# Keeping 13 of 33 FFN weight tiles from their range scan, making a norm's bias on GpSimd, and new instruction orders

## The chip, the cores and the metric

The kernel runs on the 8 cores of one Trainium2 chip. Every core runs the same program on its own share of the tokens, and no core waits for another. The time of a run is device microseconds of the slowest core.

## What is computed

One gated transformer block in float32, on x of 2 x 1024 tokens of width 512:

```python
xn = layernorm(x)                                  # without gain and shift
s = attention(xn, w_qkv, w_o, ...)                 # 16 query heads, 4 key/value heads of 128
#   q, k = layernorm(q) * g + b, then rope; causal softmax(q k / sqrt(128)) v; times w_o
g = silu(ffn(xn, wq_gate, s_gate, wq_up, s_up, wq_down, s_down))
#   ffn: W = (wq - 128) * scale; down(silu(gate(xn)) * up(xn)), 512 -> 1408 -> 512, wq are int32
return x + s * g
```

The FFN weights come as int32 numbers. The kernel multiplies in a float32 format whose products are exact only to some bits, so most operands are split into a high and a low part, each product in three passes. Integers in a narrow range need no low part, and the kernel looks at the weights to see whether they are narrow.

## The kernel before

Each core holds 256 query tokens of one of the two batches and all 1024 tokens of that batch for keys and values. Weights come in tiles of 128 x 512 (256 KB). The FFN has 33 tiles: two of gate and up and one of down for each of 11 hidden chunks (`FFN_TILES`).

The program of each engine is a list of steps written out by hand as a text (`PE_ORDER`, `ACT_ORDER`, `DVE_ORDER`, `POOL_ORDER`, `SP_ORDER`), and each step waits on semaphores. An engine works its list strictly in order, so a step that waits holds up all that stand behind it. The names in the lists, with the engine:

- `x`, `kvw`, `rope`, `norms`, `scan`, `w` on SP: loads of token block, key/value weights, rope tables, norm gains, a pair of tiles for the scan, and a weight tile for use.
- `xstat`, `xrstd`, `xnorm` (DVE, POOL, DVE): layernorm of one block of 128 tokens; `xturn` (PE) transposes it, `xhi` (ACT) and `xlo` (DVE) split it. `K`, `V` (PE): keys and values of a block, 12 matmuls each. `vhi`, `vlo`: their split.
- `stat` (DVE), `rstd` (POOL), `nbias` (DVE), `norm` (ACT): layernorm of keys or queries, rows 0 to 7 keys and 8 to 15 queries. `tables` (DVE) makes the rope tables from the loaded gains, `cross` (POOL) and `rot` (DVE) apply them, `turn` (PE), `hi`, `lo` transpose and split.
- `scan` on ACT: the squares of a pair of tiles, less a centre of 32, summed per partition. When all 17 scans are done, `judge` (DVE) and `count` (PE) find whether any weight is wide, `wide` (DVE) stores it, and PE and DVE read it into a register and branch: in the narrow case the low weights (`flo`) are left out.
- `whi`: ACT turns a loaded weight tile to its high part. `gu0` to `gu10`, `down0` to `down10` (PE): the FFN. `silu`, `hhi`, `hlo`: its middle. `Q`, `S`, `T`, `PV`, `L`, `O` (PE): queries, scores, transposed weights, their product with the values, the spread of the sums, and the output product. `least` (DVE), `exp` (ACT), `thi`, `tlo`, `linv`, `a`: the softmax. `g0`, `g1` (ACT, line 614): the silu of the gate, once for each of two token tiles, between the exponentials.

A scanned pair goes into one of three ring places of the tensor `scan` (`SCAN_RING`), and its squares are written over it; the tile is fetched a second time into one of 7 places of `w_raw`, or, once all `K` and `V` are done, one of 8 of `kv_raw`:

```python
if n >= SCAN_RING:
    sp.wait_ge(scanned, n - SCAN_RING + 1)      # line 440, SP
act.activation(here.bitcast(F32), here, ACT.Square, bias=..., accum_out=squares[:, n:n + 1])   # line 559
```

Of the kernel before, what the change touches and what calls it, by code (L numbers as in the profile page):

```python
# [73 lines left out]
W_USES = [sum(W_SLOT[j] == W_SLOT[i] for j in range(i + 1)) for i in range(len(W_TILES))]  # L74
# [14 lines left out]
xturn0 xturn1 xturn2 K0 K1 V0 K2 xturn3 V1 xturn4 V2 V3 V4 xturn5 K3 xturn6 turn0 K4 V5 xturn7 V6 turn1 K5 turn2 turn3  # L89
K6 K7 V7 count0 turn4 gu0 gu1 gu2 gu3 down0 down1 gu4 turn5 turn6 down2 down3 gu5 gu6 Q0.0 Q0.1 down4 down5 gu7 gu8  # L90
gu9 down6 turn7 turn8 gu10 down7 down8 turn9 S0.0.0 S0.1.0 S0.2.0 S0.3.0 down9 S0.4.0 S0.4.1 S0.5.0 S0.5.1 S0.6.0
T0.0.0 T0.0.1 S0.6.1 S0.7.0 S0.7.1 Q1.0 T0.0.2 T0.0.3 Q1.1 PV0.0.0 T0.1.0 L0 T0.1.1 PV0.0.1 PV0.0.2 PV0.0.3 down10
T0.1.2 T0.1.3 L1 PV0.1.0 PV0.1.1 T0.1.4 T0.1.5 PV0.1.2 PV0.1.3 turn10 T0.1.6 PV0.1.4 PV0.1.5 T0.1.7 S1.0.0 S1.1.0
# [11 lines left out]
kvhi0 kvhi1 xhi0 kvhi2 kvhi3 kvhi4 kvhi5 xhi1 kvhi6 xhi2 kvhi7 vhi0 norm0.0 norm0.1 norm1.0 norm1.1 xhi3 scan0 vhi1  # L105
scan1 xhi4 norm2.0 norm2.1 scan2 vhi2 scan3 scan4 whi0 vhi3 vhi4 xhi5 scan5 scan6 xhi6 scan7 hi0 whi1 norm3.0 norm3.1
whi2 scan8 vhi5 xhi7 scan9 scan10 vhi6 norm4.0 norm4.1 scan11 scan12 hi1 hi2 hi3 scan13 norm5.0 norm5.1 whi3 scan14
scan15 scan16 whi4 norm6.0 whi5 vhi7 norm6.1 norm7.0 norm7.1 whi6 whi7 whi8 silu0 silu1 whi9 hhi0 whi10 hi4 hhi1 whi11
silu2 silu3 whi12 whi13 hhi2 hhi3 whi14 whi15 whi16 whi17 whi18 whi19 whi20 whi21 whi22 whi23 silu4 silu5 hi5 hi6 hhi4
hhi5 whi24 whi25 whi26 whi27 whi28 whi29 whi30 norm8.0 norm8.1 silu6 norm9.0 norm9.1 hhi6 whi31 silu7 silu8 whi32  # L110
whi33 whi34 hhi7 hhi8 hi7 hi8 whi35 whi36 silu9 silu10 hi9 hhi9 exp0.0 hhi10 whi37 whi38 whi39 exp0.1 exp0.2 exp0.3
whi40 exp0.4 exp0.5 thi0.0.0 thi0.0.1 whi41 whi42 exp0.6 exp0.7 thi0.0.2 thi0.0.3 thi0.1.0 norm10.0 norm10.1 thi0.1.1
inverse0 thi0.1.2 thi0.1.3 norm11.0 norm11.1 thi0.1.4 thi0.1.5 inverse1 whi43 hi10 thi0.1.6 whi44 ahi0 exp1.0 thi0.1.7
whi45 ahi1 exp1.1 exp1.2 whi46 exp1.3 hi11 g0 thi1.0.0 thi1.0.1 whi47 whi48 whi49 whi50 exp1.4 exp1.5 exp1.6 thi1.0.2
exp1.7 thi1.0.3 norm12.0 thi1.1.0 thi1.1.1 norm12.1 thi1.1.2 inverse2 inverse3 norm13.0 norm13.1 thi1.1.3 thi1.1.4
ahi2 thi1.1.5 hi12 thi1.1.6 whi51 whi52 thi1.1.7 whi53 exp2.0 exp2.1 ahi3 hi13 whi54 exp2.2 exp2.3 thi2.0.0 thi2.0.1
whi55 whi56 exp2.4 exp2.5 exp2.6 whi57 whi58 exp2.7 thi2.0.2 thi2.0.3 norm14.0 thi2.1.0 norm14.1 thi2.1.1 thi2.1.2
inverse4 norm15.0 norm15.1 thi2.1.3 inverse5 thi2.1.4 hi14 thi2.1.5 whi59 whi60 whi61 thi2.1.6 exp3.0 hi15 thi2.1.7
# [6 lines left out]
nbias0 vlo0 xnorm4 nbias1 tables0 stat2 xlo3 xstat5 nbias2 xstat6 tables1 tables2 xlo4 xnorm5 vlo1 vlo2 xnorm6 vlo3
rot0 stat3 vlo4 xstat7 nbias3 xlo5 lo0 xnorm7 stat4 xlo6 rot1 nbias4 xlo7 rot2 vlo5 rot3 stat5 vlo6 lo1 lo2 nbias5
stat6 rot4 stat7 nbias6 judge0 lo3 wide0 nbias7 scale0 vlo7 flo0 flo1 flo2 flo3 flo4 flo5 flo6 flo7 flo8 rot5 flo9
mul0 mul1 rot6 lo4 flo10 flo11 mul2 mul3 tables3 tables4 flo12 flo13 flo14 mul4 flo15 flo20 flo21 lo5 flo22 flo23 mul5
tables5 flo24 flo25 stat8 stat9 nbias8 lo6 flo26 nbias9 mul6 flo27 rot7 flo28 flo29 flo30 rot8 flo31 mul7 mul8 rot9
# [894 lines left out]
```

## Time and profile before

| | |
|---|---|
| median of 3 runs | 238.01 us (234.8 to 248.74) |
| the profiled execution | 235.81 us, its slowest core's span 233.7 us |
| spans of the 8 cores | 229.4 to 233.7 us |
| busy share: PE, weight load, DVE, ACT, POOL | 92%, 78%, 70%, 74%, 66% |
| HBM read | 31.99 MB, 139 GB/s over the span |

Busy shares are means over stages that differ. A PE that is called busy need not run at its full rate, since matmuls overlap and their ends are modelled; how many matmuls stand in a stretch tells more.

### The profile page before, as it was taken

To read this page: it belongs to the slowest core of one execution; us is meant where nothing else is said; L and a number is where in the kernel's file an instruction comes from. 1 tells how busy PE (TensorE), PEld (TensorE's weight loads), DVE (VectorE), ACT (ScalarE), POOL (GpSimd) and SP (SyncE) were. 2 spreads that over 40 slices of the span, in tenths; PEclk is the share of its full clock that TensorE was granted. 3 is DMA by queue.
4 is the path that set the end of the run, shared out by engine and by line. 5 is a ranking of instruction groups with operands and counts; after the bars stand their busy time and mean duration, and the time that the engine had idled before them with its cause. 6 is when DMAs were issued, how large, how long until landed. Compare 5 with 4: busy or idle time off the path is not lost.

```text
span 233.7 us, 3964 instructions; the slowest of 8 cores (229.4 to 233.7 us)
## 1 busy us (share of the span) xinstructions
PE 215.9 (92%) x1190; PEld 182.8 (78%) x1190; DVE 163.9 (70%) x460; ACT 171.8 (74%) x369; POOL 153.7 (66%) x173
## 2 busy tenths in 40 slices
PE   7599998898979989999899999989999999999990
PEld 7588876686859978987788888877878897888880
DVE  3678799999955506678566884868766689965432
ACT  2564599889998969868985849799647797797440
POOL 4386059593985596695796776858883785481840
PEclk9889999999988999999999999999999999999998
DMA  5998989967999595762300601423006071000102
GB/s 151 286 311 52 293 275 278 289 216 213 299 240 329 174 279 193 149 214 77 105 0 0 209 19 48 132 61 123 0 0 178 5 204 67 3 1 0 48 7 91
DMA packets 18025, 32.83 MB, mean 141 GB/s; under 512 B 2000, under 2 KB 2640, under 8 KB 18000
## 3 DMA queue, kind: packets, MB, share of 16 engines
q1 hardware_dynamic: 18000, 32.53, 49.0%
q8 instruction: 12, 0.20, 0.4%
q14 instruction: 13, 0.11, 0.1%
HBM read 31.99 MB, written 0.52 MB: 139 GB/s over the span
## 4 chain that ended last, share of the span: by engine, by line
PE 47%; DMA 20%; ACT 13%; DVE 5%; SPq 5%; issue 4%; POOL 3%; ACTq 0%; POOLq 0%; DVEq 0%
PE work L930 9%; PE work L896 8%; PE y_ps L943 6%; PE work L847 6%; PE work L908 5%; PE work L869 5%; DMA scan<-in_wu 5%; DMA scan<-in_wd 4%; DMA scan<-in_wg 3%; PE y_ps L947 3%; ACT pbuf L621 3%; DMA kv_raw<-in_wu 3%; DMA xin<-in_x 2%; ACT scan L559 2%; DMA w_raw<-in_wg 2%
## 5 line engine op out<-in xcount | busy, mean ns | idle before, releaser
L526 POOL TENSOR_TENSOR w_low<-w_raw,w_high 128x512 fp32r<-128x512 f32 x32 | 41.6, 1327 | 11.6 <-ACT w_high L595 11.6
L780 DVE TENSOR_TENSOR pT<-work,pT 128x512 fp32r<-128x512 f32 (+3 forms) x48 | 25.6, 552 | 15.7 <-ACT pT L628 15.6
L836 PE MATMUL work<-kv_high,xT 128*128 128x512 f32 x128 | 34.9, 405 | 1.3 <-DVE xq L697 1.3
L628 ACT CAST pT<-work 128x512 fp32r<-128x512 f32 (+3 forms) x48 | 22.1, 481 | 14.8 <-PE work L908 14.6
L930 PE MATMUL work<-pT,values 128*128 128x512 f32 (+3 forms) x144 | 31.7, 355 | 0.0
L896 PE MATMUL work<-keys,q 128*128 128x512 f32 (+3 forms) x144 | 29.2, 348 | 0.0
L836 PEld LDWEIGHTS work<-kv_high,xT 128*128 128x128 f32 x128 | 23.9, 193 | 6.4 <-DVE xq L697 1.7
L621 ACT ACTIVATE pbuf<-pbuf,least 128x128 f32<-128x128 f32 (+7 forms) x32 | 24.7, 773 | 4.0 <-DVE least L773 3.8
L572 ACT ACTIVATE rot<-work,nbias,rstd 128x128 f32<-128x128 f32 x64 | 24.3, 467 | 2.8 <-DVE nbias L718 2.8
L930 PEld LDWEIGHTS work<-pT,values 128*128 128x128 f32 x144 | 23.4, 189 | 3.1 <-DVE scaled_by L787 0.4
L896 PEld LDWEIGHTS work<-keys,q 128*128 128x128 f32 x144 | 22.5, 189 | 2.4 <-DVE least L773 0.2
L559 ACT ACTIVATE scan<-scan,minus_center 128x1024 f32<-128x1024 int32 (+1 forms) x17 | 19.3, 1135 | 5.0 <-DMA scan<-in_wu 3.3
L908 PE MATMUL work<-ident,pbuf 128*128 128x128 f32 x144 | 21.3, 275 | 1.6 <-ACT pbuf L621 1.6
L908 PEld LDWEIGHTS work<-ident,pbuf 128*128 128x128 f32 x144 | 16.8, 140 | 5.2 <-issue 1.4
L773 DVE CUSTOM_DVE_ANT_0 pbuf<-work,hide 128x512 f32<-128x512 f32 (+3 forms) x32 | 17.8, 569 | 4.0 <-PE work L896 4.0
L595 ACT CAST w_high<-w_raw 128x512 fp32r<-128x512 f32 x32 | 18.8, 621 | 1.3 <-DMA w_raw<-in_wo 1.2
L727 DVE TENSOR_TENSOR rot<-rot,twist 128x512 f32<-128x512 f32 x16 | 18.1, 1131 | 1.8 <-POOL twist L522 1.3
L506 POOL TENSOR_TENSOR rstd<-veps,minus_half 128x4 f32<-128x4 f32 x16 | 17.0, 1062 | 1.3
L708 DVE BATCH_NORM_STATS2 stats<-work 128x6 f32<-128x128 f32 x64 | 14.2, 284 | 4.7 <-PE work L847 3.3
L836 PE MATMUL work<-kv_low,xT 128*128 128x512 f32 x64 | 17.5, 395 | 0.0
L847 PE MATMUL work<-w_high,xq 128*128 128x512 f32 x64 | 17.4, 396 | 0.0
L504 POOL TENSOR_TENSOR veps<-moments,eps_col 128x4 f32<-128x4 f32 x16 | 3.9, 243 | 19.8 <-DVE moments L713 19.8
(108 smaller groups left out, 480.0 us busy)
## 6 DMA issues: line engine op xcount, KB each, us to landing
w_raw<-in_wq SPq DMA_DIRECT2D x16, 256.0 KB, 3.9
w_raw<-in_wo SPq DMA_DIRECT2D x16, 256.0 KB, 4.0
scan<-in_wg SPq DMA_DIRECT2D x11, 256.0 KB, 4.8
scan<-in_wu SPq DMA_DIRECT2D x11, 256.0 KB, 5.4
scan<-in_wd SPq DMA_DIRECT2D x11, 256.0 KB, 4.6
xin<-in_x SPq DMA_DIRECT2D x8, 256.0 KB, 6.1
kv_raw<-in_wkv SPq DMA_DIRECT2D x8, 256.0 KB, 7.1
w_raw<-in_wg SPq DMA_DIRECT2D x6, 256.0 KB, 6.1
```

Source lines behind the costliest of these rows:

```text
L526: pool.tensor_tensor(w_place(i, "low"), w_place(i, "raw"), w_place(i, "high"), ALU.subtract).then_inc(w_low_done, 1)
L559: act.activation(here.bitcast(F32), here, ACT.Square, bias=minus_center[:, :], scale=1.0, accum_out=squares[:, n:n + 1]).then_inc(scanned, 1)
L572: last = act.activation(rot[:, r % ROT_RING, h * D:(h + 1) * D], src[:, h * D:(h + 1) * D], ACT.Identity, bias=nbias[:, r % 2, h:h + 1], s ...
L595: act.copy(w_place(i, "high"), w_place(i, "raw")).then_inc(w_high_done, 1)
L621: act.activation(here, here, ACT.Exp, bias=least[:, n, last:last + 1], scale=-1.0, accum_out=lsum[:, n:n + 1]).then_inc(exp_done, 1)
L628: act.copy(pT[:, n % PT_RING, 0, 0:width], t_ps[:, n % T_RING, 0:width]).then_inc(p_high_done, 1)
L780: dve.tensor_tensor(pT[:, n % PT_RING, 1, 0:width], t_ps[:, n % T_RING, 0:width], pT[:, n % PT_RING, 0, 0:width], ALU.subtract).then_inc(p ...
L836: last = pe.matmul(here, xT[:, n % XT_RING, xp, c, :], (kv_high, kv_low)[wp][:, of, c, :], start=c == 0 and xp == wp == 0, stop=c == KC - ...
L847: last = pe.matmul(here, xq[:, xp, c, tile * P:(tile + 1) * P], w_part(i, wp), start=c == 0 and xp == wp == 0, stop=c == KC - 1 and xp == 1)
L896: last = pe.matmul(here[:, 0:width], q[:, (k * TILES + tile) % Q_RING, qp, unit].rearrange("p h n -> p (h n)"), keys[:, k, kp, first:first ...
L908: last = pe.transpose(t_ps[:, n % T_RING, at * P:(at + 1) * P], weights(k, u, j, 1), ident[:, :])
L930: last = pe.matmul(a_ps[:, QUAD * P - width:], values[:, j, vp, k * D:(k + 1) * D], pT[:, n % PT_RING, pp, 0:width], start=j == 0 and vp = ...
```

## The change

Seven tiles (0 to 6) go straight to their places in `w_raw`; ACT scans them there, with the squares written to the places of `w_high`, and then uses them. Twenty tiles (13 to 32) go through the ring as before and are fetched again later. Six tiles (7 to 12) go through the ring last and stay there: their squares are written to `gate`, and `whi` reads the ring. On SP, `w7` to `w12` and four `scan` steps are gone. ACT's `whi` of a slot tile waits for its scan; the kept scans wait for each other.

`nbias` leaves DVE: `stat` ends with one more DVE instruction (minus the mean, after a wait for the moments), and POOL's `rstd` multiplies it by the inverse deviation. All five lists are new.

```diff
-SCANS = [FFN_TILES[i:i + 2] for i in range(0, len(FFN_TILES), 2)]
+IN_PLACE = W_RING
+KEPT = 2 * SCAN_RING
+SLOT_SCANS = [list(range(i, min(i + 2, IN_PLACE))) for i in range(0, IN_PLACE, 2)]
+RING_SCANS = [[i, i + 1] for i in range(IN_PLACE + KEPT, len(FFN_TILES), 2)] + [[i, i + 1] for i in range(IN_PLACE, IN_PLACE + KEPT, 2)]
+SCANS = SLOT_SCANS + RING_SCANS
...
 SP_ORDER = order("""
-x0 x1 x2 kvw0 kvw1 kvw2 kvw3 kvw4 kvw5 kvw6 x3 kvw7 x4 rope0 norms0 scan0 x5 scan1 x6 scan2 scan3 scan4 w0 scan5 scan6
+x0 x1 x2 kvw0 kvw1 kvw2 kvw3 kvw4 kvw5 kvw6 kvw7 x3 x4 x5 rope0 norms0 w0 w1 w2 w3 w4 x6 w5 w6 scan4 scan5 scan6 scan7
...
+                    pool.wait_ge(minus_means_done, r + 1)
+                    pool.wait_ge(rstd_done, r + 1)
+                    pool.tensor_tensor(nbias[:, r % 2, :], minus_means[:, r % 2, :], rstd[:, r % 2, :], ALU.mult).then_inc(nbias_done, 1)
...
                 if kind == "scan":
+                    if n < len(SLOT_SCANS):
+                        first, count = SCANS[n][0], len(SCANS[n])
+                        for i in SCANS[n]:
+                            act.wait_ge(w_in[i], 16)
+                        act.activation(w_high[:, first:first + count, :], w_raw[:, first:first + count, :].bitcast(I32), ACT.Square,
+                                       bias=minus_center[:, :], scale=1.0, accum_out=squares[:, n:n + 1]).then_inc(slots_scanned, 1)
+                    else:
+                        act.wait_ge(scan_in[m % SCAN_RING], 32 * (m // SCAN_RING + 1))
+                        if n in KEPT_SCANS:
+                            act.wait_ge(tables_ready, 1)
+                            if n > KEPT_SCANS[0]:
+                                act.wait_ge(ring_scanned, m)
...
                 if kind == "whi":
-                    act.wait_ge(w_in[W_SLOT[i]], 16 * W_USES[i])
+                    if i in KEPT_PLACE:
+                        act.wait_ge(k_done, BLOCKS)
+                        act.wait_ge(v_done, BLOCKS)
+                        act.wait_ge(ring_scanned, KEPT_PLACE[i][0] + 1)
...
-                    dve.scalar_tensor_tensor(nbias[:, r % 2, :], moments[:, r % 2, :, 0], -1.0, rstd[:, r % 2, :],
-                                             ALU.mult, ALU.mult).then_inc(nbias_done, 1)
+                    dve.wait_ge(moments_done, r + 1)
+                    dve.tensor_scalar(minus_means[:, r % 2, :], moments[:, r % 2, :, 0], -1.0, None, ALU.mult).then_inc(minus_means_done, 1)
```

SP, the loads around the rope tables, before (`xin` are token blocks: the first row is block 4, the last block 5):

```order
L425 DMA xin<-in_x 128x512
L430 DMA k_rope<-in_k_rope 128x1536
L431 DMA q_rope<-in_q_rope 128x384
L434 DMA rows<-in_qg 128x128
L434 DMA rows<-in_qb 128x128
L434 DMA rows<-in_kg 128x128
L434 DMA rows<-in_kb 128x128
L442 DMA scan<-in_wg 128x512
L442 DMA scan<-in_wu 128x512
L425 DMA xin<-in_x 128x512
```

and now (the second row holds blocks 3, 4 and 5):

```order
L441 DMA kv_raw<-in_wkv 128x512 x8
L438 DMA xin<-in_x 128x512 x3
L443 DMA k_rope<-in_k_rope 128x1536
L444 DMA q_rope<-in_q_rope 128x384
L447 DMA rows<-in_qg 128x128
L447 DMA rows<-in_qb 128x128
L447 DMA rows<-in_kg 128x128
L447 DMA rows<-in_kb 128x128
L475 DMA w_raw<-in_wg 128x512
L475 DMA w_raw<-in_wu 128x512
```

Block 5 moved ahead of the rope tables, the gains and the first weight tiles.

ACT, from the first `vhi` or `xhi3` to the second scan, before (`values` is `vhi`, `rot` is `norm`, `xT` and `xq` are `xhi`):

```order
L587 CAST values<-work 128x512
L572 ACTIVATE rot<-work,nbias,rstd 128x128 x8
L553 CAST xT<-work 128x512
L554 CAST xq<-work 128x4x32
L559 ACTIVATE scan,squares<-scan,minus_center 128x1024
L587 CAST values<-work 128x512
L559 ACTIVATE scan,squares<-scan,minus_center 128x1024
```

and now:

```order
L570 CAST xT<-work 128x512
L571 CAST xq<-work 128x4x32
L602 ACTIVATE rot<-work,nbias,rstd 128x128 x4
L618 CAST values<-work 128x512 x2
L602 ACTIVATE rot<-work,nbias,rstd 128x128 x4
L618 CAST values<-work 128x512
L570 CAST xT<-work 128x512
L571 CAST xq<-work 128x4x32
L578 ACTIVATE w_high,squares<-w_raw,minus_center 128x1024
L630 ACTIVATE w_high<-w_raw,minus_zero_point 128x512 x2
L578 ACTIVATE w_high,squares<-w_raw,minus_center 128x1024
```

Two more `vhi` and one more `xhi` stand ahead of the first scan, and the first two `whi` directly behind it.

ACT, around `g0` (`gate`), before (`pbuf` are the exponentials, `pT` is `thi`, `aT` is `ahi`):

```order
L621 ACTIVATE pbuf,lsum<-pbuf,least 128x256
L621 ACTIVATE pbuf,lsum<-pbuf,least 128x384
L595 CAST w_high<-w_raw 128x512
L621 ACTIVATE pbuf,lsum<-pbuf,least 128x512
L583 CAST q<-work 128x4x4x32
L614 ACT_TABLE_LOAD
L614 ACTIVATE gate<-gate 128x512
L628 CAST pT<-work 128x512
L628 CAST pT<-work 128x384
L595 CAST w_high<-w_raw 128x512 x4
L621 ACT_TABLE_LOAD
L621 ACTIVATE pbuf,lsum<-pbuf,least 128x640
```

and now:

```order
L659 ACTIVATE pbuf,lsum<-pbuf,least 128x256
L633 CAST w_high<-w_raw 128x512
L652 ACT_TABLE_LOAD
L652 ACTIVATE gate<-gate 128x512
L633 CAST w_high<-w_raw 128x512
L659 ACT_TABLE_LOAD
L659 ACTIVATE pbuf,lsum<-pbuf,least 128x384
L679 CAST aT<-scaled_by 128x512
L614 CAST q<-work 128x4x4x32
L659 ACTIVATE pbuf,lsum<-pbuf,least 128x512
```

`g0` with its two table loads moved ahead of the third exponential of head group 1, with one weight cast in place of four before the next exponential. `g1` moved likewise, from behind the last exponential of all to a place ahead of the first of head group 2, so that one table load is added.

## Rows read from the trace of the kernel before

**Rows 1.** All cores: us from first to last instruction, mean granted TensorE clock.
```profile
core 1: 230.1 us, clock 0.999
core 2: 233.7 us, clock 0.982
```

**Rows 2.** Core 2, the chain that ended last: start, us, what.
```profile
57.92 5.90 DMA scan<-in_wd
...
80.02 6.29 DMA kv_raw<-in_wu
```

**Rows 3.** Core 2, timeline of PE: start, us, instructions, [idle before <- releaser].
```profile
61.39 1.98 PE L836 MATMUL work<-kv_high,xT 128*128 128x512 f32 x8
63.20 1.07 PE L836 MATMUL work<-kv_low,xT 128*128 128x512 f32 x4
64.11 1.07 PE L836 MATMUL work<-kv_high,xT 128*128 128x512 f32 x4
...
67.72 7.47 PE L869 MATMUL work<-xq,w_high 128*128 128x256 f32 x48 [0.54 <-ACT w_high L592]
...
87.11 1.22 PE L869 MATMUL work<-xq,kv_high 128*128 128x256 f32 x8 [0.64 <-ACT kv_high L592]
...
115.22 0.96 PE L908 MATMUL work<-ident,pbuf 128*128 128x128 f32 x7 [1.03 <-ACT pbuf L621]
...
155.64 1.06 PE L908 MATMUL work<-ident,pbuf 128*128 128x128 f32 x8 [0.60 <-ACT pbuf L621]
```

**Rows 4.** Cores 1 and 5, timeline of PE: the first matmuls of the FFN.
```profile
68.16 5.98 PE L869 MATMUL work<-xq,w_high 128*128 128x256 f32 x48 [0.55 <-ACT w_high L592]
69.46 5.99 PE L869 MATMUL work<-xq,w_high 128*128 128x256 f32 x48 [0.55 <-ACT w_high L592]
```

**Rows 5.** Core 2, timeline of ACT: `vhi0`, the first scan, the last read of a sum.
```profile
20.96 0.59 ACT L587 CAST values<-work 128x512 fp32r<-128x512 f32 x1 [5.69 <-PE work L836]
...
26.48 1.15 ACT L559 ACTIVATE scan<-scan,minus_center 128x1024 f32<-128x1024 int32 x1 [1.47 <-DMA scan<-in_wu]
...
65.61 0.19 ACT L559 ACTIVATION_READ_ACCUMULATOR scan<-scan,minus_center 128x1 f32 x1
```

**Rows 6.** Core 2, ACT's groups, 25 to 68 us: busy us, mean ns | idle before.
```profile
L559 ACT ACTIVATE scan<-scan,minus_center 128x1024 f32<-128x1024 int32 (+1 forms) x17 | 19.3, 1135 | 5.0 <-DMA scan<-in_wu 3.3 <-DMA scan<-in_wg 1.4 <-DMA scan<-in_wd 0.2
...
L587 ACT CAST values<-work 128x512 fp32r<-128x512 f32 x7 | 4.0, 579 | 0.0
...
L553 ACT CAST xT<-work 128x512 fp32r<-128x512 f32 x4 | 2.3, 579 | 0.0
L583 ACT CAST keys<-work 128x512 fp32r<-128x512 f32 x4 | 2.1, 578 | 0.0
L554 ACT CAST xq<-work 128x128 fp32r<-128x128 f32 x5 | 1.4, 281 | 0.0
```

**Rows 7.** Core 2, timeline of DVE: the first table step, and the judgement.
```profile
24.78 0.69 DVE L673 TENSOR_TENSOR k_tables<-rows,k_rope 128x512 f32<-128x512 f32 x1 [1.98 <-DMA rows<-in_kb]
...
65.83 0.17 DVE L648 TENSOR_REDUCE most<-squares 128x1 f32<-128x17 f32 x1 [1.51 <-ACT scan L559]
```

**Rows 8.** Core 2, DMA issues at 9.65 (block 4) and 14.49 us (block 5): us to landing.
```profile
xin<-in_x SPq DMA_DIRECT2D x1, 256.0 KB, 5.7
...
xin<-in_x SPq DMA_DIRECT2D x1, 256.0 KB, 13.2
```

**Rows 9.** Core 2, timeline of ACT around `g0`, and a wait in head group 2.
```profile
143.43 1.28 ACT L614 ACT_TABLE_LOAD   x1
144.72 0.63 ACT L614 ACTIVATE gate<-gate 128x512 f32<-128x512 f32 x1
...
171.28 0.51 ACT L621 ACTIVATE pbuf<-pbuf,least 128x256 f32<-128x256 f32 x1 [2.25 <-DVE least L773]
```

**Rows 10.** Core 2, two groups of the key and query norm, by shape.
```profile
L718 DVE SCALAR_TENSOR_TENSOR nbias<-moments,rstd 128x4 f32<-128x4 f32 x16 | 4.0, 250 | 2.0 <-POOL rstd L506 2.0
L504 POOL TENSOR_TENSOR veps<-moments,eps_col 128x4 f32<-128x4 f32 x16 | 3.9, 243 | 19.8 <-DVE moments L713 19.8
```

More of the change, by code:

```diff
@@ L73 @@
 W_SLOT = [i % WIDE_W_RING if i < len(EARLY_TILES) else (i - len(EARLY_TILES)) % W_RING for i in range(len(W_TILES))]
-W_USES = [sum(W_SLOT[j] == W_SLOT[i] for j in range(i + 1)) for i in range(len(W_TILES))]
+W_LOADS = [sum(W_SLOT[j] == W_SLOT[i] and j not in KEPT_PLACE for j in range(i + 1)) for i in range(len(W_TILES))]
 W_BEFORE = [max((j for j in range(i) if W_SLOT[j] == W_SLOT[i]), default=None) for i in range(len(W_TILES))]
@@ L88 @@
 PE_ORDER = order("""
[L89 to L93, printed above, removed]
@@ L99 @@
-S3.2.0 turn15 S3.3.0 T2.1.7 PV2.1.5 PV2.1.6 S3.4.0 PV2.1.7 S3.4.1 S3.5.0 T3.0.0 S3.5.1 S3.6.0 S3.6.1 T3.0.1 T3.0.2
-PV3.0.0 S3.7.0 S3.7.1 O4 PV3.0.1 L6 T3.0.3 T3.1.0 PV3.0.2 PV3.0.3 L7 T3.1.1 T3.1.2 O5 T3.1.3 PV3.1.0 T3.1.4 PV3.1.1
-PV3.1.2 T3.1.5 T3.1.6 PV3.1.3 PV3.1.4 T3.1.7 PV3.1.5 PV3.1.6 PV3.1.7 O6 O7
+xturn0 xturn1 xturn2 K0 K1 V0 xturn3 V1 V2 xturn4 xturn5 V3 K2 K3 V4 xturn6 V5 turn0 V6 turn1 K4 turn2 K5 xturn7 K6 V7
+turn3 K7 count0 gu0 gu1 turn4 gu2 gu3 down0 down1 gu4 gu5 down2 down3 turn5 turn6 Q0.0 Q0.1 gu6 down4 down5 gu7 gu8
@@ L102 @@
+PV3.1.1 T3.1.5 T3.1.6 PV3.1.2 PV3.1.3 PV3.1.4 T3.1.7 PV3.1.5 PV3.1.6 PV3.1.7 O6 O7
 """)
 ACT_ORDER = order("""
[L105 to L118, printed above, removed]
@@ L119 @@
-exp3.1 exp3.2 exp3.3 exp3.4 thi3.0.0 thi3.0.1 ahi4 ahi5 exp3.5 whi62 exp3.6 exp3.7 thi3.0.2 thi3.0.3 thi3.1.0 whi63
-thi3.1.1 thi3.1.2 inverse6 inverse7 ahi6 thi3.1.3 thi3.1.4 thi3.1.5 thi3.1.6 thi3.1.7 whi64 g1 ahi7
+kvhi0 kvhi1 xhi0 kvhi2 kvhi3 kvhi4 xhi1 kvhi5 kvhi6 kvhi7 xhi2 xhi3 norm0.0 norm0.1 vhi0 vhi1 norm1.0 norm1.1 vhi2
+xhi4 scan0 whi0 whi1 scan1 vhi3 whi2 scan2 xhi5 scan3 scan4 norm2.0 norm2.1 scan5 xhi6 vhi4 scan6 scan7 norm3.0
+norm3.1 scan8 vhi5 vhi6 scan9 hi0 scan10 hi1 hi2 scan11 whi3 scan12 xhi7 scan13 norm4.0 norm4.1 scan14 norm5.0 scan15
@@ new lines @@
+norm5.1 scan16 hi3 whi4 whi5 norm6.0 norm6.1 whi6 vhi7 whi7 whi8 silu0 silu1 norm7.0 norm7.1 whi9 hhi0 hhi1 whi10
+whi11 whi12 silu2 silu3 whi13 hhi2 hhi3 whi14 whi15 whi16 whi17 hi4 silu4 silu5 whi18 whi19 whi20 whi21 hhi4 whi22
+whi23 hhi5 hi5 whi24 whi25 whi26 whi27 whi28 whi29 hi6 whi30 silu6 norm8.0 norm8.1 norm9.0 norm9.1 whi31 whi32 whi33
+silu7 whi34 whi35 hhi6 hhi7 silu8 hhi8 silu9 hi7 hi8 silu10 whi36 whi37 whi38 hhi9 exp0.0 hi9 exp0.1 exp0.2 whi39
+hhi10 exp0.3 exp0.4 whi40 whi41 exp0.5 exp0.6 exp0.7 whi42 thi0.0.0 thi0.0.1 thi0.0.2 thi0.0.3 norm10.0 norm10.1
@@ L125 @@
[L125 to L129, printed above, removed]
@@ L401, in w_place @@
             slot = W_SLOT[i]
+            if what == "raw" and i in KEPT_PLACE:
+                n, half = KEPT_PLACE[i]
+                return scan[:, n % SCAN_RING, half * DIM:(half + 1) * DIM].bitcast(F32)
             if slot < W_RING:
@@ L437, in _ @@
                 if kind == "scan":
-                    n, = a
+                    n = a[0] - len(SLOT_SCANS)
                     if n >= SCAN_RING:
-                        sp.wait_ge(scanned, n - SCAN_RING + 1)
-                    for i, (_, of, part) in enumerate(SCANS[n]):
-                        sp.dma_start(scan[:, n % SCAN_RING, i * DIM:(i + 1) * DIM],
+                        sp.wait_ge(ring_scanned, n - SCAN_RING + 1)
+                    for half, i in enumerate(RING_SCANS[n]):
+                        _, of, part = FFN_TILES[i]
+                        sp.dma_start(scan[:, n % SCAN_RING, half * DIM:(half + 1) * DIM],
                                      (t["wg"], t["wu"], t["wd"])[part][of]).then_inc(scan_in[n % SCAN_RING], 16)
```

101 lines of the change are left out of this document (64 added, 37 removed).

## The prediction

> **What bounds the kernel now.** I read first the list of cores: spans go up to 233.7 us on core 2, and the clock column shows that core 2 was granted 0.982 of the clock where core 1 had 0.999 [rows 1]. The slowest core is therefore one that lost some matmuls to the half clock. Then the chain of waits of core 2: up to 66 us it runs through loads of the scan and ACT's scans, later through PE with short pieces of ACT, and once through a load of an FFN tile [rows 2]. So there are three stages, and each has its own limit.
>
> Stage A goes from the start to `gu0`, the first FFN matmuls, at 67.72 us on core 2 and 68.16 and 69.46 on cores 1 and 5 [rows 3, 4]. In it PE has `K` and `V`, a block in 2.72 us (12 matmuls from 61.39 to 64.11), and ends them at 65.2 [rows 3]. ACT reads the last scan's sum until 65.80 [rows 5], and DVE stood 1.51 us for it before it could judge [rows 7]. PE, ACT and the scan loads thus end together, and a gain in one of them alone is small. ACT's groups show the loads' share: 17 scans of 1.14 us, and 5.0 us of waiting for scan tiles [rows 6].
>
> Stage B is the FFN. Its matmuls are dense; the row to see is the idle 0.64 us at 87.11, for a tile that was issued only at 80.02 and took 6.29 us to land [rows 2, 3]. Stage C is the attention, dense but for short idle pieces in front of `T`, which wait for ACT's exponentials: 1.03 us at 115.22, 0.60 us at 155.64 [rows 3].
>
> **The change, stage A.** Before, the last scan had ahead of it on SP 33 scanned tiles and four loads for use; now 33 tiles in all. Four tiles are 1 MB. That they leave the queue is worth something only where ACT waited for a load. I therefore follow ACT's list to the last scan.
>
> Start of the first scan: ACT must now first do `xhi3`, `norm0`, `vhi0`, `vhi1`, `norm1`, `vhi2` and `xhi4`. `V0` ends at about 20.9, since `vhi0` waited for it until 20.96 [rows 5]. PE then has `xturn3`, `V1`, `V2` and `xturn4`: 2 x 2.72 for the blocks [rows 3] and, as an estimate, 0.4 for each `xturn` (four matmuls of a quarter of the width, 0.23 by width alone, more for four starts), so 27.1; `xhi4` takes 0.58 + 0.28 [rows 6], and the first scan starts at 28.0, against 26.48 before [rows 5].
>
> From there to the end of the last scan it was 39.3 us (26.48 to 65.80), of which 5.0 - 1.5 = 3.5 us waited for scan tiles (the 1.47 us ahead of the first scan lie outside) [rows 5, 6]. Of the rest, 35.8, two `vhi` and one `xhi` now lie ahead of the first scan, and `hi3` behind the last: 2 x 0.58 + 0.86 + 0.58 = 2.6, less about 0.1 of overlap for each of the four, so 2.2 [rows 6]. That leaves 33.6. New are ACT's waits for its own scans (three `whi` groups behind a slot scan, two kept scans); a read of the sum takes 0.19 [rows 5], and I take 0.1 for each, 0.5 in all. Loads: 7 tiles and the first three ring pairs now have no ring place to wait for, so only 10 of the 17 scans can wait; at most 10/17 of 3.5, 2.1 us, at least nothing; I take 1.0, as the queue is less full. The last scan then ends at 28.0 + 33.6 + 0.5 + 1.0 = 63.1, between 62.1 and 64.2, against 65.80.
>
> Judge, count and branch took 65.80 to 67.72 [rows 3, 5] with `turn4`, 0.4 as an `xturn`, between; it now stands behind `gu1`, so 1.5 is left, and `gu0` starts at 64.6, 3.1 us earlier. I do not take all of it. Rope tables and gains now stand behind block 5 on SP, which waits for `xturn2`, so they land some 1.5 us later than the 24.78 at which DVE could start the tables [rows 7]; `cross0`, `rot0` and `turn0` hang on them, and `turn0` stands in PE's row ahead of `V6`. PE's own work after `V0` is 13 blocks, 35.4 us, and nine transposes, 3.6 us: 59.9 without any stall, and 61.5 to 64 if it keeps some of the stalls that now bring it to 65.2. I take 2.3 us for stage A, between +0.5 (loss) and 4.2 (no wait for loads, no stall of PE: 62.1 + 1.4).
>
> **Stage B.** `whi7` to `whi12` find their tiles in the ring, so only `w13` and `w14` have to be fetched as soon as `K` and `V` are done, and `gu6`, which stood 0.64 us, now follows `Q0`, 5.5 us later. Its tile still needs `down1` to end and to land, but has that much more time. The kept `whi` wait for `K7` and `V7`, with `silu0` and `silu1` behind them on ACT; both blocks end before ACT has worked off the last scan and the ten steps behind it, so this wait costs nothing (if `K7` were late, `gu3` would wait with it). Gain 0.6, between 0 and 0.64 [rows 3]. The loads that vanish later in the FFN were waited for by nobody, and cost nothing now.
>
> **Stage C.** `g0` with its two table loads stood ahead of `exp1.4`, and the idle 0.60 at 155.64 waits on the exponentials behind it; it now stands two exponentials earlier, where PE still has `S1` ahead. The table load for the first exponential, too, comes before three weight casts rather than with `T` waiting. I take half of the 1.03 + 0.60 [rows 3] and another 0.3 for what follows them, 1.1 in all. `g1` gets a load of its own in the middle: 1.28 us as in the row at 143.43, plus the silu 0.63 and the way back 1.28 [rows 9], 3.2 us of ACT ahead of `exp2.0`. The cover is ACT's wait of 2.25 us at 171.28 [rows 9] and shorter ones; if the cover is gone, 1.3 us are lost.
>
> A rule speaks against this. The row shows that a load takes 1.28 us and that the silu starts 1.29 us after it began [rows 9]. The Trainium skill (ScalarE: Activation LUTs, What ACT_TABLE_LOAD costs) counts about 1283 ns for the load and a drain of about 1380 ns besides, and its section on table sets says to group functions by set, which the new place of `g1` does not. By the page a switch would cost 2.66 us, and the sum here, were it uncovered, would be 1.4 us higher for each switch; the trace agrees with the load and shows no such drain.
>
> `nbias` goes from DVE (16 of 0.25 us) to POOL (16 more instructions, by the nearest row 0.24 us each) and DVE gets 16 short ones in its place [rows 10]. DVE's wait for POOL there, 2.0 us in all [rows 10], goes, and with it a hop between engines; POOL is 66% busy. POOL's new instruction waits for the mean, made on DVE well before, and for its own `rstd`, with `cross` queued behind it. I set the edit at nothing, between a gain of 1.0 (half of those waits) and a loss of 1.0 (a quarter of the 3.9 us on POOL's way to `cross`). For stage C together 1.1, between -1.3 and 3.0.
>
> **Sum.** 2.3 + 0.6 + 1.1 = 4.0 us. Against the profiled execution, 235.81, that is 231.8 (bounds 228.0 and 237.6). That execution lies 0.9% under the median of the runs shown, 238.01, and between it and the lowest, 234.8, so it is the base.
>
> **The rivals.** Larger gain: after the judgement core 2 ran its first 48 FFN matmuls in 7.47 us where core 1 needed 5.98 [rows 3, 4], the half clock after PE had stood still. If the judgement now finds PE with less of a gap, that 1.5 goes as well, and if the K/V part has no stall, 4.2 replaces 2.3 and the sum is 4.0 + 1.5 + 1.9 = 7.4: 228.4. For it: most cores had no such stretch, and core 5, which started `gu0` latest, gains most from earlier tiles. Against: the gap between `K7` and `gu0` is still there, and the slowest of eight cores is always one with bad luck.
>
> No gain: the loads were not the limit. PE, DVE and ACT are each nearly full from 25 to 65 us, so `gu0` moves by 0.5 or less, and stage C trades one stall for another: 235.3. For it: PE ended at 65.2, only 0.6 us before the last scan.
>
> Slower: block 5. In DVE's list its statistics now stand ahead of `xnorm3`, and `xturn3` stands right behind `V0` in PE's. Block 5 took 13.2 us to land, block 4 only 5.7 [rows 8]. Issued at about 11.4, with 13.2 us it would land at 24.6; with 1.0 for `xstat5` and 0.5 for `xnorm3`, `xturn3` starts at 26.1 rather than 21.0. PE, and ACT behind it, lose 5.1 us and 1.5 at the half clock; against the gain of 2.3 in stage A that is 4.3 slower, and without the gains elsewhere 240.1. It decides from a landing later than 19.4. Against it: the slow landing had rope tables, gains and a scan pair ahead, and these now stand behind.
>
> **How the numbers follow.** Forecast 0.50 (229.5 to 234.5), larger gain 0.22, no gain 0.18, slower 0.10. About 2%, 4.7 us, is what a measurement of this kernel can tell from no change; faster than that is below 231.1. Two fifths of the forecast's chance lie there, and all of the larger gain: 0.20 + 0.22 and a little, 0.43. Slower by as much takes the slower case at its worse half and a little more, 0.07; within 2% 0.50. The range 227.6 to 237.6 holds the forecast, most of the larger gain, and no gain, and leaves out the slower case.
>
> **What would show it.** In the profile of the changed kernel: `gu0` at 64 to 66 us; scans that wait for loads 2 us or less in all; the last scan at about 63; no idle time for a weight tile in the FFN; HBM read down by 13 tiles, 3.4 MB; six table loads rather than five; `xturn3` directly behind `V0` without idle time. The prediction is wrong if `gu0` is not earlier, if PE stands for `xturn3` or `turn0`, or if stage C, which I know least, moves by more than 3 us either way.

## The result and the profile after

The changed kernel takes 1.0075 times the time of the kernel before, 95% interval 1.0043 to 1.0106: 238.2 us on the mean of 16 runs. It was forecast 4.0 us faster and came out nearly 2 us slower. Runs in which a die stood at a lower clock than the other are left out of every ratio here; more of those fell to the kernel before (14 of 20 against 4), so plain medians would mislead.

In the rows PE is TensorE, ACT ScalarE, DVE VectorE and POOL GpSimd. Three marks of TensorE's timeline cut the span: the start of `gu0`, the first transpose `T0.0.0` of the attention, and the first matmul of `O0`. All times are us. Each number is the mean of the eight cores of one profiled run.

| kernel | `gu0` starts | `gu0` to `T0` | `T0` to `O0` | `O0` to last matmul |
|---|---|---|---|---|
| before | 68.19 | 45.70 | 22.34 | 90.11 |
| after | 66.27 | 45.54 | 22.32 | 93.55 |

The first stage gained 1.9 us, the attention lost 3.4 behind `O0`, and the last matmul ended 1.35 later (the stores behind it took 1.0 less). The core that is slowest now gained nothing even in the first stage: core 5 began `gu0` at 69.46 before [rows 4] and at 69.63 now. The list of cores after (span, granted clock), for the best and the worst:

```profile
core 4: 228.5 us, clock 0.991
core 5: 235.3 us, clock 0.971
```

TensorE's timeline after, where rows 3 and 4 stand before: core 4 up to the first FFN tile, then core 5, its early wait and its first FFN tile.

```profile
62.09 0.35 PE L895 MATMUL work<-any_wide,ones 128*128 128x1 f32 x2 [1.40 <-DVE any_wide L689]
63.50 5.56 PE L906 MATMUL work<-xq,w_high 128*128 128x256 f32 x32 [1.05 <-ACT w_high L630]
...
14.80 1.12 PE L859 MATMUL work<-ident,xin 128*128 128x128 f32 x4 [6.03 <-DVE xin L730]
...
69.63 4.07 PE L906 MATMUL work<-xq,w_high 128*128 128x256 f32 x32 [1.04 <-ACT w_high L630]
```

Core 4 stood 1.40 us for the judgement and 1.05 behind it, and then ran its first 32 matmuls in 5.56 us, where core 5 needed 4.07. Six of the eight cores did so; before it was core 2 alone [rows 3]. Core 5 was held up early instead: it had its first key weight tile at 12.9 us, the other seven at 7.3 to 8.2, and `xnorm2`, for which TensorE stood 6.03 us, is behind a step for that tile on VectorE.

The scans on ScalarE of core 4, the first and the last read of a sum [rows 5]:

```profile
27.65 1.16 ACT L578 ACTIVATE w_high<-w_raw,minus_center 128x1024 fp32r<-128x1024 int32 x1
...
61.30 0.19 ACT L589 ACTIVATION_READ_ACCUMULATOR gate<-scan,minus_center 128x1 f32 x1
```

Core 4 is the best of the eight: its last scan ended at 61.5, the mean of the cores is 64.2, against 66.1 before.

The loss stands at one place, the same on all cores. In the kernel before, core 4 went through `turn11` and `O1` without a gap (TensorE, then `ahi1` on ScalarE):

```profile
137.41 0.60 PE L854 MATMUL work<-ident,rot 128*128 128x128 f32 x4
137.77 1.18 PE L943 MATMUL y_ps<-w_high,aT 128*128 128x512 f32 x4
```
```profile
136.98 0.62 ACT L641 CAST aT<-scaled_by 128x512 fp32r<-128x512 f32 x1 [2.86 <-DVE scaled_by L787]
```

Now, TensorE around `turn11` and `O1` (lines 891, 980, 984) on core 4, and `O1` on core 0:

```profile
134.58 0.63 PE L891 MATMUL work<-ident,rot 128*128 128x128 f32 x4
137.14 1.17 PE L980 MATMUL y_ps<-w_high,aT 128*128 128x512 f32 x4 [1.93 <-issue]
138.14 1.09 PE L980 MATMUL y_ps<-w_low,aT 128*128 128x512 f32 x4
...
140.40 1.17 PE L980 MATMUL y_ps<-w_high,aT 128*128 128x512 f32 x4 [1.94 <-issue]
141.41 1.58 PE L980 MATMUL y_ps<-w_low,aT 128*128 128x512 f32 x4
142.79 1.91 PE L984 MATMUL y_ps<-w_high,aT 128*128 128x512 f32 x4
```

The profile writes "issue", it names no releaser; the wait is for `ahi1`, whose input, VectorE's `scaled_by`, had long been there. VectorE and ScalarE on core 4:

```profile
131.94 0.69 DVE L824 TENSOR_TENSOR scaled_by<-work,scaled_by 128x512 f32<-128x512 f32 x1 [1.03 <-PE work L967]
```
```profile
132.07 1.28 ACT L652 ACT_TABLE_LOAD   x1
133.37 0.63 ACT L652 ACTIVATE gate<-gate 128x512 f32<-128x512 f32 x1
133.91 0.60 ACT L633 CAST w_high<-w_raw 128x512 fp32r<-128x512 f32 x1
134.53 1.28 ACT L659 ACT_TABLE_LOAD   x1
135.82 0.61 ACT L659 ACTIVATE pbuf<-pbuf,least 128x384 f32<-128x384 f32 x1
136.34 0.19 ACT L659 ACTIVATION_READ_ACCUMULATOR pbuf<-pbuf,least 128x1 f32 x1
136.44 0.60 ACT L679 CAST aT<-scaled_by 128x512 fp32r<-128x512 f32 x1
```

`ahi1`'s input was there at 132.63, and `ahi1` ran at 136.44: `g0`, two table loads, a weight cast and `exp1.2` stood ahead of it. It is so on every core: counted from `O0`'s first matmul, the input comes at 0.96 us and `ahi1` starts at 4.8; in the kernel before the input came at 2.4, and `ahi1` started at once. Behind the stop some cores fell to half the clock. TensorE's windows 137 to 145 us (busy, matmuls, granted clock, DMA share, GB/s), of cores 0 and 4:

```profile
137.00:145.00 8.00, 6.07 (x23) 0.80 0.00 0
...
137.00:145.00 8.00, 7.62 (x40) 1.00 0.45 124
```

Cores 0, 2, 5, 6 and 7 show 0.79 to 0.90 there and 94.0 to 94.2 us from `O0` to the end; cores 1, 3 and 4 show 1.00 and 92.6.

What else was foretold, on the page and in core 2's groups (the norm's rows by line, before and after; nbias as in rows 10):

```profile
HBM read 28.58 MB, written 0.52 MB: 124 GB/s over the span
```
```profile
L572 ACT ACTIVATE rot<-work,nbias,rstd 128x128 f32<-128x128 f32 x64 | 24.3, 467 | 2.8 <-DVE nbias L718 2.8
L602 ACT ACTIVATE rot<-work,nbias,rstd 128x128 f32<-128x128 f32 x64 | 24.3, 471 | 0.2 <-POOL nbias L523 0.2
...
L523 POOL TENSOR_TENSOR nbias<-minus_means,rstd 128x4 f32<-128x4 f32 x16 | 3.8, 238 | 2.3
```

Every core makes six table loads, where it made five.

### The profile page after: what moved, and what is told of

It is laid out like the page before. It is cut to its first block and busy times, and to the rows that moved or that the text cites. A ratio compares the mean times of both kernels' runs of the same rounds, so it can differ in the third digit from the quotient of the medians.

```text
span 235.3 us, 3998 instructions; the slowest of 8 cores (228.5 to 235.3 us)
## 1 busy us (share of the span) xinstructions
PE 216.1 (92%) x1190; PEld 183.8 (78%) x1190; DVE 160.7 (68%) x460; ACT 172.4 (73%) x370; POOL 153.5 (65%) x189
## 5 line engine op out<-in xcount | busy, mean ns | idle before, releaser
L543 POOL TENSOR_TENSOR w_low<-w_raw,w_high 128x512 fp32r<-128x512 f32 x32 | 40.9, 1302 | 26.7 <-ACT w_high L633 26.6
L873 PE MATMUL work<-kv_high,xT 128*128 128x512 f32 x128 | 36.0, 412 | 0.0
L933 PE MATMUL work<-keys,q 128*128 128x512 f32 (+3 forms) x144 | 30.5, 354 | 1.1 <-ACT q L614 0.8
L873 PEld LDWEIGHTS work<-kv_high,xT 128*128 128x128 f32 x128 | 24.4, 198 | 5.4 <-DVE keys L768 0.4
L933 PEld LDWEIGHTS work<-keys,q 128*128 128x128 f32 x144 | 23.4, 192 | 4.9 <-issue 1.2
L535 POOL TENSOR_TENSOR twist<-rot,k_tables 128x256 f32<-128x256 f32 x16 | 12.8, 820 | 10.1 <-DVE k_tables L719 7.9
L873 PE MATMUL work<-kv_low,xT 128*128 128x512 f32 x64 | 18.1, 405 | 0.0
L873 PEld LDWEIGHTS work<-kv_low,xT 128*128 128x128 f32 x64 | 12.6, 197 | 2.9
L764 DVE TENSOR_TENSOR rot<-rot,twist 128x512 f32<-128x512 f32 x16 | 14.3, 895 | 0.6
```

What stands on the lines that cost most here:

```text
L543: pool.tensor_tensor(w_place(i, "low"), w_place(i, "raw"), w_place(i, "high"), ALU.subtract).then_inc(w_low_done, 1)
L873: last = pe.matmul(here, xT[:, n % XT_RING, xp, c, :], (kv_high, kv_low)[wp][:, of, c, :], start=c == 0 and xp == wp == 0, stop=c == KC - ...
L933: last = pe.matmul(here[:, 0:width], q[:, (k * TILES + tile) % Q_RING, qp, unit].rearrange("p h n -> p (h n)"), keys[:, k, kp, first:first ...
```

## The experiments

Theory A: the loss is ScalarE's order, `g0` with its loads ahead of `ahi1`, and half the clock behind the stop. Rival B: the rest of the new attention order, or GpSimd's bias. A third, H, came with the profile: TensorE's wait at the judgement costs clock too, which eats the first stage's gain. Ratios are to the kernel before on the same chip.

**`g0` put back** (changed kernel):

```diff
-... exp1.1 whi46 g0 whi47 exp1.2 ahi1 hi11 exp1.3 thi1.0.0
+... exp1.1 whi46 whi47 exp1.2 ahi1 hi11 exp1.3 g0 thi1.0.0
```

> The changed kernel with one step moved: ScalarE's g0 (a silu between two table loads) stands behind exp1.3 again, so that ahi1 and hi11 go ahead of it. Theory A (ScalarE's order: g0 holds up ahi1, for which TensorE's second output projection O1 waits, and the pause costs the clock on top): the stop of 1.93 us before O1 goes on all eight cores, the clock from 137 to 145 us is 1.00 on each, the stretch from O0's first matmul to the last one shrinks from 92.55 to 94.19 us to about 90.2, and the ratio to the kernel before comes down from 1.0075 to 0.990 to 0.998. Theory B (the loss lies in the rest of the attention order or in GpSimd's new multiplication; O1's stop would come back as another wait): the stretch stays over 92 us and the ratio over 1.003.

Measured: 0.9968 (0.9927 to 1.0009); `O0` to end 90.9 on all cores, clock 1.00 from 137 to 145 us on all. TensorE on core 1, `turn11` and `O1` without a gap:

```profile
139.20 0.63 PE L891 MATMUL work<-ident,rot 128*128 128x128 f32 x4
139.58 1.18 PE L980 MATMUL y_ps<-w_high,aT 128*128 128x512 f32 x4
```

One moved step gives back 2.6 of the 3.4 us: theory A. The other 0.8 is not traced to one step: there are two stops of 0.5 us later, ahead of an `L` and of a `T`, in place of one of 0.42 ahead of `turn12`. The old attention order does not win it back (the early part alone, below).

**`g0` ahead of `ahi1` in the kernel before:** `whi45 g0 ahi1 exp1.1`.

> The kernel before with one step moved: ScalarE's g0 stands ahead of ahi1, all else as it was. Theory A: TensorE stops about 1.9 us before O1 on every core, some cores then go at 1.2 GHz for a while, O0 to end grows from about 90.1 to 92.5 to 94.2 us, ratio 1.009 to 1.018. Theory B: TensorE finds O1's input in time or makes the stop good later, ratio 0.997 to 1.003.

Measured: 1.0036 (0.9987 to 1.0085); `O0` to end 90.6, no stop at `O1`. A, as stated there, missed; what came instead is a stop of 0.68 us ahead of the next `T`, for an exponential, on every core. ScalarE on core 1:

```profile
138.68 1.28 ACT L614 ACT_TABLE_LOAD   x1
139.97 0.63 ACT L614 ACTIVATE gate<-gate 128x512 f32<-128x512 f32 x1
141.52 0.62 ACT L641 CAST aT<-scaled_by 128x512 fp32r<-128x512 f32 x1 [0.92 <-DVE scaled_by L787]
```

Here `g0` ran while `ahi1` would have waited for VectorE anyway. What counts is what stands between an input's arrival and its step.

**`ahi1` moved instead** (changed kernel): `exp1.1 whi46 ahi1 g0 whi47 exp1.2 hi11`.

> The changed kernel with one step moved: ahi1 goes ahead of g0 on ScalarE, g0 stays behind whi46 (so g0 is 4 steps earlier than in the run that put it back). The run with g0 ahead of ahi1 in the kernel before had cost only 0.4 us, so the refined theory is: what counts is what stands between the moment ahi1's input is ready and ahi1, here g0 with a table load before and one after it, whi47 and exp1.2, 3.8 us in all; g0 alone is not the cause. It expects TensorE's stop before O1 gone, O0 to end 90.5 to 91.2 us, ratio within 0.004 of the 0.9968 of the run with g0 put back. Rival: g0's place before hi11 is the cause in itself (hi11 and the second half of the scores come late then): a stop of 0.5 us or more appears ahead of S1.4 and O0 to end stays over 91.7.

Measured: 1.0018 (0.9988 to 1.0049); `O0` to end 91.9. `O1`'s stop is gone, but the stretch is longer than the theory allowed, and the rival's stop ahead of `S1.4` is not there either: a stop of 0.89 us stands ahead of `turn11`. Core 3, VectorE, GpSimd and TensorE:

```profile
140.52 1.67 DVE L764 TENSOR_TENSOR rot<-rot,twist 128x512 f32<-128x512 f32 x1
```
```profile
140.14 1.49 POOL L557 TENSOR_TENSOR aT<-scaled_by,aT 128x512 fp32r<-128x512 f32 x1 [0.47 <-ACT aT L679]
```
```profile
142.33 0.63 PE L891 MATMUL work<-ident,rot 128*128 128x128 f32 x4 [0.89 <-DVE rot L764]
```

`ahi1` releases GpSimd's `alo1`, which now starts just ahead of VectorE's `rot11`; that takes 1.66 to 1.67 us on all eight cores, 0.69 with `g0` put back, where `alo1` runs at another time. The ratio also holds a late first stage (`gu0` at 68.2), which this edit does not touch.

**The early part alone:** the changed kernel to the first scores, then the orders of before.

> The changed kernel up to the first scores of the attention, and from there the kernel before's orders on every engine (GpSimd keeps the bias). Theory A: within 0.5 us of the run with g0 alone put back, so O0 to end about 90.1 us. Theory B: over 1 us faster than that run, since the other moves of the attention then cost too. As the prediction priced the early part (2.3 us of the first stage and 0.6 of the second), the ratio would be about 0.988; if only the mean of the cores starts its FFN earlier and the latest core does not, 0.994 to 1.000.

Measured: 0.9935 (0.9885 to 0.9986); `O0` to end 91.1, against 90.9 with `g0` put back: as A has it. With the bias on GpSimd the rest of the new attention order costs nothing against the old one. But the early part is worth about half of what was priced.

**GpSimd's bias alone** (kernel before), and **the same multiplication twice**:

> The kernel before with one part of the change alone: GpSimd makes the norm's bias behind the inverse deviation, VectorE only the negated mean. The prediction priced it at 0: ratio 0.998 to 1.002. Rival: the sixteen multiplications on GpSimd push its crossings and weight lows back, 1.004 or more, with TensorE's waits for the rotated rows longer; or the rotations come earlier where ScalarE waited 2.8 us for them, 0.996 or less.

> The kernel before with the bias on GpSimd, as in the run of that part alone, and the same multiplication made a second time into a spare buffer ahead of it (16 multiplications of 128 x 4 more, the result unchanged). If GpSimd's multiplication itself makes the 1.0115 of that run (four undisturbed runs), doubling it adds as much again on the way to the norm, ratio 1.015 to 1.025. Theory 0 (its 0.2 us an instruction is small, the chain to the rotated rows grows by some tenths, and the rest of 1.0115 is the spread of the first loads): ratio 1.002 to 1.012, O0 to end 90.5 to 91.2 us.

Measured: 1.0115 (1.0029 to 1.0202, four runs) and 1.0023 (0.9967 to 1.0080); `O0` to end 90.6 and 90.5, against 90.1 before. This half of B is there: TensorE waits longer for the rotated rows. Ahead of `turn12` it stands 0.73 to 0.75 us on the eight cores in place of 0.42, ahead of `turn14` 0.43 in place of 0.19. `turn12` on core 0, before and with the bias alone:

```profile
162.48 0.63 PE L854 MATMUL work<-ident,rot 128*128 128x128 f32 x4 [0.42 <-DVE rot L727]
```
```profile
160.20 0.63 PE L855 MATMUL work<-ident,rot 128*128 128x128 f32 x4 [0.75 <-DVE rot L728]
```

Doubling makes these two stops no longer (0.49 to 0.58 and 0.5), and the ratio is lower, so the instruction does not make the rest of the 1.0115. That lies ahead of `gu0` (latest core 72.0 and 71.1, against 69.5, 70.8 and 72.7 in three profiles with the old early order and the bias on VectorE) and was not separated from the spread of the first loads. With the new attention order both stops are gone.

**The bias back on VectorE** (`g0` put back):

> The changed kernel with g0 put back and the norm's bias on VectorE again, three steps behind each row's statistics. The prediction priced GpSimd's part at 0, the run of it alone in the kernel before came out at 1.0115. Theory 0: in the changed order it costs nothing, so ratio within 0.004 of 0.9968. Rival: it costs about 1 per cent here too, so ratio 0.985 to 0.990, with the FFN's start 1 us or more earlier on the mean or O0 to end shorter by 0.4.

No ratio is given: one run counts, 241.27 us against 237.87 for the kernel before. On the six cores that were granted 0.98 to 0.99 of the clock `O0` to end is 92.2, 1.3 more than with GpSimd. Neither theory foretold that. The places I gave the sixteen steps may be poor ones; no gain is shown for either.

**The judgement covered** (`g0` put back):

```diff
+                    for _ in range(10):
+                        pe.matmul(y_ps[:, 0, 0:P], ident[:, :], ident[:, :], start=True, stop=True)
                     pe.wait_ge(any_wide_done, 1)
                     pe.matmul(here[:, 0:1], ones[:, :], any_wide[:, :], start=True, stop=True).then_inc(counted, 1)
+                    ... four more
```

> The changed kernel with g0 put back and with idle matmuls on TensorE while it would wait for the judgement: ten of 128 x 128 ahead of count0's wait and four between count0 and gu0, into a bank that is not in use yet. Theory H (TensorE's wait of 1.4 to 3.5 us there costs the clock of the first FFN tiles as well): the granted clock from 64 to 76 us is 1.00 on nearly all cores, the first 32 matmuls of gu0 take 4.1 us in place of 5.4 to 6.6, gu0 to the first transpose of the attention shrinks from 46.6 us on the mean of the cores to 45.2, ratio 0.990 (0.986 to 0.994). Rival: the clock falls anyway, or the 2 to 3 us of matmuls push gu0 back as much as they save: ratio 0.995 to 1.000.

Measured: 0.9897 (0.9862 to 0.9932); `gu0` to `T0` 45.1 against 46.6. Core 1:

```profile
64.89 2.50 PE L896 MATMUL y_ps<-ident 128*128 128x128 f32 x20 [0.25 <-ACT rot L603]
67.22 0.28 PE L898 MATMUL work<-any_wide,ones 128*128 128x1 f32 x2
67.36 1.14 PE L900 MATMUL y_ps<-ident 128*128 128x128 f32 x8
68.54 4.07 PE L911 MATMUL work<-xq,w_high 128*128 128x256 f32 x32
```

The first 32 matmuls take 4.07 or 4.08 us on every core, and the ratio was 0.9968 without the cover: theory H. **The same cover in the kernel before** (four and two):

> The kernel before with idle matmuls at the judgement, four of 128 x 128 ahead of count0's wait and two behind it, all else as it was. Theory H (the cover pays for the wait that the change made, TensorE's 1.4 to 3.5 us at the judgement; in the kernel before TensorE comes there about when the judgement does, and only one core in eight paid for it): ratio 0.997 to 1.003. Rival: the cover is worth as much there, so it has nothing to do with the change: ratio 0.990 to 0.995.

Measured: 0.9979 (0.9933 to 1.0025). No gain is shown there: the cover is worth something only where the change had made TensorE wait.

**Narrow scans:** 32 columns of each tile are read, so the rest goes unchecked.

> The changed kernel with g0 put back, in which each scan of the FFN's weights reads 32 columns of a tile in place of 512: the check for wide values is left out for the rest of the tile; loads, slots and waits are as they were. Theory W (after the change ScalarE's scans end the first stage; TensorE is done 1.4 to 3.5 us ahead of the judgement): ScalarE is freed of 17 x some 1.1 us, TensorE's wait for the judgement falls below 0.5 us on cores whose weights landed in time, and the FFN starts 2 to 4 us earlier on the mean (about 64 us against 67.5). Rival L (the landing of the scanned tiles ends it): the wait for the judgement stays over 1.5 us, with ScalarE waiting for the scan tiles' transfers.

Measured: 0.9775 (0.9709 to 0.9842, two runs); `gu0` at 64.1 on the mean, TensorE's wait for the judgement gone on two cores and 0.3 to 1.7 on the others. Scanning time ends the first stage now (W), with landings (7.3 us of waiting per core) close behind.

**The scans first:** `norm4`, `norm5` and `whi3` behind the last scan.

> The run with the judgement covered, and on ScalarE the conversion whi3 and the norms of rows 4 and 5 (four groups of 1.5 us) behind the last scan, xhi7 one scan earlier; the cover ahead of count0 is 4 matmuls in place of 10. The run with narrow scans gave the first stage 3.5 us back, so theory W says that ScalarE's queue up to the last scan ends the first stage: 3.7 us less work ahead of it brings the last scan from 65.0 us on the mean of the cores to 62.8 to 64 (part goes into waits for landing tiles), the FFN to 65.3 to 66.3, and the ratio to 0.980 to 0.988. Rival L: the scans then wait for their tiles as much longer, or the norms are missed by turn4 and turn5, ratio 0.988 to 0.994.

Measured: 1.0143 (1.0069 to 1.0217): both theories missed. Core 0, TensorE and ScalarE:

```profile
69.83 1.12 PE L892 MATMUL work<-ident,rot 128*128 128x128 f32 x4 [8.70 <-ACT rot L603]
```
```profile
58.44 1.15 ACT L590 ACTIVATE scan<-scan,minus_center 128x1024 f32<-128x1024 int32 x1 [2.72 <-DMA scan<-in_wu]
...
66.53 1.15 ACT L590 ACTIVATE gate<-scan,minus_center 128x1024 f32<-128x1024 int32 x1 [1.42 <-DMA scan<-in_wu]
```

`turn3` takes the PSUM bank of `K4`, which `norm4` frees, so `K7` came 9 us late; and the last scan ended at 65.6 all the same (65.0 with the judgement covered), waiting for tiles 6.7 us instead of 3.7. So the rival's longer wait for the tiles came too, but what made the loss was in neither theory: a norm that looked free held a bank.

**Six kept tiles fetched again** (judgement covered):

> The run with the judgement covered, in which the six tiles kept in the scan ring are fetched again into the slots that the kernel before used (1.6 MB more on each core), after the last scan; the seven tiles scanned in their slots stay as they are. The prediction gave the kept tiles the stop of 0.6 us in the FFN. Theory 0: the second fetch hides behind the FFN's matmuls, as most of it did before, ratio 0.987 to 0.992. Rival: TensorE stops again for a weight tile at gu2 or later, and the FFN, gu0 to the first transpose, grows from 45.1 us on the mean by 0.6 or more, ratio 0.992 to 0.997.

Measured: 0.9872 (0.9782 to 0.9961), `gu0` to `T0` 45.1 as without: the second fetch hides behind the FFN.

**`hi9` ahead of `exp0.0`** (judgement covered):

> The run with the judgement covered, and ScalarE's hi9 ahead of exp0.0: in the changed order hi9 stands behind exp0.0 and its table load of 1.28 us, and TensorE stops 0.7 to 0.8 us ahead of S0.4 for it on every core. It is the same pattern as g0 and ahi1, so the theory expects that stop gone, T0.0.0 not later by more than 0.3 us, gu0 to the first transpose 0.5 to 0.8 us shorter (44.4 on the mean of the cores against 45.1), ratio 0.985 to 0.989. Rival: the exponentials come 0.6 us later and TensorE stops for them ahead of T0.0.0 as in the kernel before (1.03 us there), ratio 0.989 to 0.993.

Measured: 0.9871 (0.9827 to 0.9915), within the interval of the run without it. The stop moved, from `S0.4` with the judgement covered (first row) to `T0.0.0` here (second), both on core 1:

```profile
109.98 2.20 PE L938 MATMUL work<-keys,q 128*128 128x384 f32 x9 [0.83 <-ACT q L615]
```
```profile
113.00 0.63 PE L950 MATMUL work<-ident,pbuf 128*128 128x128 f32 x4 [0.77 <-ACT pbuf L660]
```

So the rival's stop came (its ratio, 0.989 to 0.993, did not). This kernel, the one before it and the one with the judgement covered are 1.0 to 1.3% faster than the kernel before, and are not told apart.

## Why the prediction was wrong

**Stage C is the step that failed.** "It now stands two exponentials earlier, where PE still has `S1` ahead": of `g0`'s new neighbours only the exponentials were weighed. The order shown ahead of the prediction has `aT` behind `g0`, and `O1` waits for it. In place of a gain of 1.1 came 1.93 us of stop and up to 1.6 at half the clock. `g0` put back shows it. Stage C moved by 3.4 us, which the prediction had named as a sign of being wrong. The price of a table load was right: the silu starts 1.30 us after the load begins (132.07, 133.37). By the Trainium skill (ScalarE: Activation LUTs, What ACT_TABLE_LOAD costs) a drain comes on top; no row here shows it, and the sum goes by the rows. `g1`'s extra switch caused no stop of TensorE in the profile with `g0` put back.

**Stage A had the right sign but was priced too high, and a cost was left out.** Means over four profiles with the new early order (after, `g0` put back, `ahi1` moved, early alone) and two with the old (before, `g0` ahead):

| | last scan | `K7` ends | `gu0` |
|---|---|---|---|
| old early order | 66.5 | 66.6 | 68.6 |
| new early order | 65.2 | 63.6 | 67.3 |

TensorE gained 2.9 us, the scans 1.3 (1.9 from before to after alone), and the judgement passes on the smaller. The sum gave the scans 2.7: it followed ScalarE's queue, but the tiles still landed late, 1.9 to 3.7 us of waiting behind the first scan against the 1.0 taken, and the first scan itself began at 28.2 to 29.0, not 28.0. From the last scan to `gu0` the sum had 1.5 us; it is 2.0 to 2.3 on the cores of these profiles, so taking `turn4` out of that gap gave nothing. So TensorE, now early, stands 2.2 us on the mean for the judgement (0.3 to 3.5) where it had stood 0.6 (0 to 2.2), and 1.05 more behind it, with `turn4` gone from the gap, in place of 0.55; the half clock after it costs 1.5 us. The rival "larger gain" had that half clock going away. It spread from one core to six, and covering it is worth 0.7%.

**Stage B** was right that the second fetch is not waited for any more and that this is worth little; fetching six of the tiles again costs nothing measurable. Only cores 0 and 2 had stood for a weight tile before (0.51 and 0.64 us), so the 0.6 was not there to gain on the other six. The stop of 1.03 us ahead of `T0.0.0` [rows 3] went, but one of 0.73 came ahead of `S0.4`.

**The bias** at nothing: ScalarE's wait for it fell from 2.8 to 0.2 us, and no end-to-end gain is shown. In the old order it made TensorE's two stops 0.6 us longer, within the 1.0 allowed; its 1.0115 alone is more, and that rest stays open. HBM read fell by 3.4 MB, as said. The slower rival, block 5, did not come as priced: `xturn3` stood 0.46 and 0.36 us on cores 4 and 6. Core 5's 6.03 us is ahead of `xturn2`: `xnorm2` stands behind `kwlo0` on VectorE, which waited 5.54 us for the late key weight tile.

By terms, on the mean of the cores: `gu0` -1.9, FFN -0.2, attention +3.4; forecast -2.3, -0.6, -1.1.

## What to carry to other kernels

Before a step moves up an in-order queue, list each step it passes, when that step's input is there and who waits for it; what the moved step costs is what it delays of those, not its own time. A stop of TensorE can be paid twice, once as the stop and once as the matmuls behind it at the lower clock (here on five cores of eight at `O1`, on six at the judgement), and idle matmuls in the gap buy the second part back. When several engines end a stage together, a gain in one of them shows up as a wait of that engine.

## What the runs showed of the hardware

VectorE's addition of two SBUF operands took 1.67 us in place of 0.69 when GpSimd's subtraction had started 0.38 us ahead of it (`ahi1` moved, core 3), and ended 0.56 us behind GpSimd's end (142.19 and 141.63). The same addition is made 128 times on the eight cores of the kernel before: 87 times a GpSimd product or difference was under way, and it took 1.10 to 1.70 us and ended 0.54 to 0.56 behind that; 36 times nothing of GpSimd's was under way, and it took 0.69. The Trainium skill (SBUF — State Buffer, SBUF: two separate sides) describes a port pair that the two engines share as an exclusive lock, held for a whole instruction by whichever starts first; the trace agrees in these. In the other five GpSimd's power for `rstd` (128x4) was under way, and the addition took 0.69 all the same: there the wait was not for the whole instruction.

Stops of equal length did not cost the same clock: after 1.92 to 1.94 us ahead of `O1` five cores were granted 0.79 to 0.90 of the clock from 137 to 145 us (1.2 GHz for part of it, 2.4 for the rest) and three 1.00. The stops at the judgement, 1.4 to 2.4 us and 1.05 more, lowered it on six cores of eight; cores 0 and 5, with 1.35 and 1.72, kept 1.00. In the kernel before core 2 stood 1.15 us there and lost clock, and core 3 stood 2.09 and did not.
